# Deformable sampling with looped gathers from fixed index buffers, and one tile of four summed in two parts that TensorE's transposes add

## The chip, the cores and the metric

One core of a Trainium2 chip runs the whole kernel. The metric is device time in microseconds for one execution, four images through four layers.

## The reference

Four layers, each `x = x + conv(group_norm(x))`, on x of shape (4, 256, 56, 56) in float32. Layer 0 is an involution, layer 2 a per-pixel dynamic convolution. Layers 1 and 3 are deformable convolutions, and the change is in these two:

```python
h_im = base_y[None] + off_y        # off_y, off_x: a 3x3 convolution of x
w_im = base_x[None] + off_x
y0 = jnp.floor(h_im)
x0 = jnp.floor(w_im)
lh, lw = (h_im - y0, w_im - x0)
hh, hw = (1.0 - lh, 1.0 - lw)
sampled = (hh * hw)[:, None] * gather(y0, x0) + (hh * lw)[:, None] * gather(y0, x0 + 1) \
    + (lh * hw)[:, None] * gather(y0 + 1, x0) + (lh * lw)[:, None] * gather(y0 + 1, x0 + 1)
sampled = sampled * mask[:, None]
return jnp.einsum('nckhw,ock->nohw', sampled, dcn_w)
```

So each of 9 taps of each pixel is a weighted sum of four neighbours (corners) over 256 channels, and a 256 x 256 product per tap follows.

## The kernel before

Every engine runs its own program, loops over the four images, and waits on semaphores that it counts by hand. For each image there are two sampling stages, functions named `deform` (and `gather` on GpSimd), `which` = 0 and 1, so eight in the kernel. Ahead of each, `positions` on VectorE works out the row numbers (IDX) and the four corner weights (W4) in three calls, and the normalized image is written to a scratch tensor in device memory, pixel by pixel, so that one row of 4 KB holds the four corners of a sampling point.

A stage works on tiles of 128 pixels, GT = 4 tiles to a group, six full groups and a rest of 64 pixels. Inside a group it goes tap by tap (k = 0 to 8). One tap of a group is:

- GpSimd: four indirect DMAs (L398), one per tile, each of 128 rows of 4 KB into QUAD[k % 3]. A slot of this ring of three is free when VectorE has summed tap k - 3 (semaphore `corners`), asked for once per half, that is for each two tiles.
- ScalarE: `scale0` writes SAMP = corner 0 times its weight, four copies (L533). It does this two taps ahead, then `evacuate` copies the transposed tap k out of PSUM (L548).
- VectorE: `add_corners`, three more corners for four tiles, twelve operations "corner times weight plus SAMP" (L1120). One group late, after taps 2 and 3, `add_group` adds the finished group to XC (L1141, for the second stage L1143), and after two later taps it takes statistics (L907).
- TensorE: `turn` transposes tap k + 1 of all four tiles (L789, eight transposes), and `contract` multiplies tap k with the weights (L808, eight products 128x512), into PSUM banks 4 + 2*odd + oh, where `odd` alternates with the group. Ahead of the first product of group g it waits on `def_done`, which counts the additions of `add_group`:

```python
pe.wait_ge(def_done, b * (2 * NG * CH) + g * CH + which * NG * CH + CH)
```

`def_done` begins with a credit of CH = 2 that VectorE gives at the start. The wait thus asks that all groups up to g - 1 are added. GpSimd's gathers are written out one by one in the program (the loop over groups is unrolled), the other engines loop over pairs of groups.

Of the kernel before, what the change touches and what calls it, by code (L numbers as in the profile page):

```python
# [21 lines left out]
P = 128  # L22
# [50 lines left out]
AB_WORDS = RING * GT * C + 2 * CH * GPX + 128  # L73
# [11 lines left out]
def build(nc, x, reduce_wt, span_wt, span_br, bn, prelu, off1_wt, off1_b, dcn1_wt, dyn_wt, dyn_b,  # L85
          off3_wt, off3_b, dcn3_wt, bias3, shift, groups, sel, sel3, base, out):
    with ExitStack() as ctx:
# [38 lines left out]
        with ExitStack() as released:  # L126
# [8 lines left out]
                for r in range(RING)]  # L135
# [15 lines left out]
                 for r in range(2)]  # L151
        N9 = NQ * TAPS
# [16 lines left out]
        W4 = sb("W4", [QP, 4, N9])  # L169
        ST = sb("ST", [P, CH, NCHUNK, 6])  # L170
# [32 lines left out]
        mask_ready, pos_dve = sem("mask_ready"), sem("pos_dve")  # L203
        quad_in = [[sem(f"quad_in{r}_{f}") for f in range(2)] for r in range(RING)]
# [22 lines left out]
        def stage_at(b, which):  # L227

            return b * (2 * CORNERS) + which * CORNERS
# [12 lines left out]
        def settle(eng):  # L242


            eng.sem_inc(settled, 1)
# [9 lines left out]
        def _(sp):  # L255
# [62 lines left out]
            def image(b, more):  # L318
# [30 lines left out]
        def _(pool):  # L349
# [24 lines left out]
            def gather(b, which):  # L374

                at = stage_at(b, which)
                pool.wait_ge(pos_dve, b * (2 * N_CALL * N_POS) + which * N_CALL * N_POS + N_IDX)
                pool.wait_ge(scratch_done, b * (2 * N_SCR) + (which + 1) * N_SCR)
                settle(pool)
                for g in range(NG):  # L380
                    for k in range(TAPS):
                        tap, r = g * TAPS + k, k % RING
                        for t in range(GT if g < NFULL else 1):
                            T, half = g * GT + t, t // HALF
                            n = QP if g < NFULL else REST
                            if t % HALF == 0 and tap >= RING:

                                if tap - RING < NFULL * TAPS:
                                    pool.wait_ge(corners, at + (tap - RING) * STEPS + (STEPS - 1 + half))
                                else:  # L390
                                    pool.wait_ge(corners, at + NFULL * TAPS * STEPS + (k - RING + 1) * 3)
                                settle(pool)
                            for call, (first, _) in enumerate(CALLS):
                                if k == 0 and first > 0 and g * GT + t == max(first, g * GT):
                                    pool.wait_ge(pos_dve, b * (2 * N_CALL * N_POS)
                                                 + (which * N_CALL + call) * N_POS + N_IDX)
                                    settle(pool)
# [910 lines left out]
```

## Time and profile before

| what | us |
|---|---|
| median of 3 runs | 5845.39 |
| lowest and highest run | 5826.83, 5858.29 |
| time of the profiled execution | 5897.99 |
| its span, first to last instruction | 5896.1 |
| TensorE / VectorE / GpSimd / ScalarE busy | 4691.5 / 4630.6 / 3740.0 / 1638.6 |

Busy time counts instructions at work, not waits. All engines share the work of several stages with different limits, so these sums say little of one stage. The mean granted clock of TensorE is 0.892 of full speed.

### The profile page before, as it was taken

How to read it: one execution, taken by the hardware profiler on the slowest of the kernel's cores; microseconds unless marked ns; L12 is line 12 of the kernel's file. 1: busy time of each engine (PE TensorE's matmuls, PEld its weight loads, DVE VectorE, ACT ScalarE, POOL GpSimd, SP SyncE). 2: the span in 40 equal slices, each digit the busy share in tenths (PEclk: the TensorE clock that was granted, in tenths of full speed). 3: DMA queues.
4: the chain of work that ended last, by engine and by line, in shares of the span. 5: the costliest groups of instructions: out<-in, count | busy, mean ns of one | idle time of the engine just before them, and what ended most of it. 6: DMA issues, size and time to landing. Idle time of an engine off the chain costs nothing.

```text
span 5896.1 us, 88392 instructions
## 1 busy us (share of the span) xinstructions
PE 4691.5 (80%) x25936; PEld 3336.6 (57%) x25936; DVE 4630.6 (79%) x8201; ACT 1638.6 (28%) x3694; POOL 3740.0 (63%) x2537
## 2 busy tenths in 40 slices
PE   6987779767898777967689876897778986789767
PEld 6873348434797334934378733583348873458334
DVE  7996779677798677967689877796768977878676
ACT  1113340234111344034311134403431113430333
POOL 5875853487586675357668667535756857742676
PEclk9998889889899887989889988898889998889888
DMA  1008860688000885079700188507870028941786
GB/s 36 0 16 300 298 250 0 244 320 309 20 0 30 306 313 216 2 279 337 268 7 0 56 297 325 187 16 285 331 255 6 0 67 308 334 155 36 278 309 247
DMA packets 334309, 1038.79 MB, mean 176 GB/s; under 512 B 36442, under 2 KB 104874, under 8 KB 330925
## 3 DMA queue, kind: packets, MB, share of 16 engines
q0 software_dynamic: 254592, 924.96, 42.8%
q1 hardware_dynamic: 79404, 110.44, 5.4%
q8 instruction: 101, 1.65, 0.1%
q14 instruction: 212, 1.73, 0.1%
HBM read 968.08 MB, written 67.19 MB: 176 GB/s over the span
## 4 chain that ended last, share of the span: by engine, by line
DVE 26%; PE 26%; issue 23%; POOL 11%; DMA 9%; ACT 3%; DVEq 2%; POOLq 0%; SPq 0%; ACTq 0%
PE PS L846 11%; POOL ARENA L398 10%; DVE AB L1120 9%; DMA ARENA<-sampling_scratch,IDX 8%; PE PS L808 7%; DVE AB L993 7%; DVE DW L993 4%; PE PS L741 3%; DVE ARENA L993 2%; ACT AB L533 1%; PE PS L729 1%; DVE ST L907 1%; ACT XG L449 1%; PE PS L754 1%; PE PS L789 1%
## 5 line engine op out<-in xcount | busy, mean ns | idle before, releaser
L398 POOL DMA_INDIRECT ARENA<-sampling_scratch,IDX x1800 | 2308.1, 1282 | 1202.1 <-issue 469.6
L1120 DVE SCALAR_TENSOR_TENSOR AB<-ARENA,W,AB 128x256 f32<-128x256 f32 x5184 | 2096.2, 478 | 654.2 <-ACT AB L533 631.0
L808 PE MATMUL PS<-AB,DW 128*128 128x512 f32 (+1 forms) x4032 | 1881.2, 619 | 758.5 <-ACT AB L548 273.1
L808 PEld LDWEIGHTS PS<-AB,DW 128*128 128x128 f32 x4032 | 810.1, 225 | 1532.7 <-issue 874.9
L533 ACT ACTIVATE AB<-ARENA,W 128x256 f32<-128x256 f32 x1728 | 772.6, 501 | 1266.5 <-DMA ARENA<-sampling_scratch,IDX 1266.4
L548 ACT ACTIVATE AB<-PS 128x512 f32<-128x512 f32 (+1 forms) x1008 | 486.4, 532 | 568.1 <-PE PS L789 431.5
L789 PEld LDWEIGHTS PS<-SH,AB 128*128 128x128 f32 x3456 | 414.2, 143 | 343.0 <-issue 182.4
L360 POOL TENSOR_TENSOR LW<-ARENA,AB 118x1792 f32<-118x1792 f32 x112 | 364.1, 3251 | 325.2 <-ACT AB L477 187.6
L789 PE MATMUL PS<-SH,AB 128*128 128x128 f32 x3456 | 467.0, 278 | 111.1 <-DVE AB L1120 110.1
L993 DVE TENSOR_TENSOR ARENA<-ARENA,PS 118x1792 f32<-118x1792 f32 x224 | 441.2, 2008 | 1.7 <-ACT ARENA L455 1.7
L993 DVE TENSOR_TENSOR AB<-ARENA,PS 118x1792 f32<-118x1792 f32 x224 | 441.1, 2008 | 0.0
L993 DVE TENSOR_TENSOR DW<-ARENA,PS 118x1792 f32<-118x1792 f32 x224 | 440.8, 2006 | 0.0
L371 POOL TENSOR_TENSOR AB<-AB 118x768 f32<-118x768 f32 x224 | 408.0, 1822 | 34.8 <-DVE AB L993 17.1
L652 PE MATMUL PS<-SPW,T 128*118 128x112 f32 x3136 | 423.7, 275 | 0.0
L418 POOL TENSOR_TENSOR AB<-AB 128x448 f32<-128x448 f32 x112 | 155.6, 1390 | 395.7 <-DVE AB L1211 395.7
L652 PEld LDWEIGHTS PS<-SPW,T 128*118 128x118 f32 x3136 | 365.4, 185 | 40.4 <-issue 40.4
L455 ACT ACTIVATE ARENA<-PS 118x256 f32 (+1 forms) x136 | 51.9, 385 | 1132.0 <-PE PS L629 1131.6
L1211 DVE SCALAR_TENSOR_TENSOR AB<-PS,LB,XG 128x448 f32<-128x448 f32 x504 | 333.5, 679 | 27.2 <-PE PS L846 25.6
L846 PE MATMUL PS<-XHI,WLO 128*128 x1008 | 292.6, 372 | 31.0 <-DVE WLO L1229 31.0
L669 PE MATMUL PS<-SH,ARENA 118*128 118x118 f32 x2464 | 290.2, 264 | 4.5 <-DVE ARENA L993 2.8
L846 PE MATMUL PS<-XLO,WHI 128*128 x1008 | 291.0, 370 | 0.0
L846 PE MATMUL PS<-XHI,WHI 128*128 x1008 | 290.7, 369 | 0.0
(106 smaller groups left out, 5041.9 us busy)
## 6 DMA issues: line engine op xcount, KB each, us to landing
sampling_scratch<-ARENA SPq DMA_DIRECT2D x88, 512.0 KB
ARENA<-sampling_scratch,IDX POOLq DMA_INDIRECT x1800, 6.1
DW<-in_dcn_wt SPq DMA_DIRECT2D x8, 2304.0 KB, 8.5
XC<-in_x SPq DMA_DIRECT2D x28, 448.0 KB, 6.4
out<-XC SPq DMA_DIRECT2D x28, 448.0 KB, 5.5
LW<-in_dyn_wt SPq DMA_DIRECT2D x4, 2304.0 KB, 8.4
sampling_scratch<-ARENA SPq DMA_DIRECT2D x16, 256.0 KB
sampling_scratch<-ARENA SPq DMA_DIRECT2D x8, 384.0 KB
```

Of the source, the lines that this page charges most:

```text
L360: pool.tensor_tensor(PROD[JP].rearrange("p (n c) -> p n c", c=C // G), XPM[:, bass.ds(h0 * C, K * C)].rearrange("p (n c) -> p n c", c=C // G),
L371: pool.tensor_tensor(pr[:, 3 * C:6 * C], pr[:, 0:3 * C], pr[:, 3 * C:6 * C], ALU.add)\
L398: pool.indirect_dma_start(out=QUAD[r][t][0:n], out_offset=None, in_=quads, in_offset=bass.IndirectOffsetOnAxis(ap=IDX[0:n, T * TAPS + k:T ...
L533: last = act.activation(SAMP[k % RING][t], QUAD[k % RING][t][:, 0:C], ACT.Copy, scale=W4[:, 0, bass.ds(g * (GT * TAPS) + (t * TAPS + k), 1)])
L548: last = act.activation(SAMPT[(odd + k) % 2][h][:, 0:n], PS[:, 2 * ((odd + k) % 2) + h, 0:n], ACT.Copy)
L652: last = pe.matmul(dst, T[:, c, s].rearrange("p r w -> p (r w)")[:, K - 1 - j:K - 1 - j + IP], SPW[:, c, j * KG:(j + 1) * KG], start=False ...
L789: last = pe.transpose(PS[:, 2 * ((odd + k) % 2) + h, t * QP:(t + 1) * QP], SAMP[k % RING][t][:, h * P:(h + 1) * P], IDENT)
L808: last = pe.matmul(PS[:, 4 + 2 * odd + oh, 0:n], DW[:, h, k * C + oh * P:k * C + (oh + 1) * P], SAMPT[(odd + k) % 2][h][:, 0:n], start=(k ...
L846: last = pe.matmul(PS[:, m % DRING, 0:NPIX], w[:, h, k * C + oh * P:k * C + (oh + 1) * P], v[:, h, bass.ds(n * NPIX, NPIX)], start=(i == 0 ...
L993: dve.tensor_tensor(PROD[j].rearrange("p (n c) -> p n c", c=C // G), XPM[:, bass.ds(h0 * C, K * C)].rearrange("p (n c) -> p n c", c=C // G ...
L1120: last = dve.scalar_tensor_tensor(out=SAMP[k % RING][t], in0=QUAD[k % RING][t][:, (c + 1) * C:(c + 2) * C], scalar=W4[:, c + 1, bass.ds(g ...
L1211: dve.scalar_tensor_tensor(out=DPROD[m % DRING].rearrange("p (r w) -> p r w", w=W), in0=PS[:, m % DRING, 0:NPIX].rearrange("p (r w) -> p r ...
```

## The change

GpSimd's gathers become a loop over pairs of groups. A DMA needs a fixed address for its index column, so the 36 index columns of a group are copied by GpSimd into one of two buffers (IDXS), the next group's while the present one is at tap 5. ScalarE does the same with the weights (WS), after tap 4. Credits on two semaphores replace special cases: `corners` begins at RING*STEPS, so that the first three taps wait like all others, and `def_done` begins at 2*CH; the waits on `def_done` of VectorE and of SyncE are raised by CH, TensorE's is not. Of each four tiles the last (SPLIT) is summed in two parts: SAMP holds corners 0 and 1, a new SAMPB holds corners 2 and 3, of which corner 2 is written by ScalarE. TensorE transposes both into the same place in PSUM, the second accumulating.

```diff
+SPLIT = GT - 1
+AB_WORDS = RING * (GT + 1) * C + 2 * CH * GPX
...
         def stage_at(b, which):
 
-            return b * (2 * CORNERS) + which * CORNERS
+            return b * (2 * CORNERS) + (which * CORNERS + RING * STEPS)
...
-                    sp.wait_ge(def_done, b * (2 * NG * CH) + g * CH + NG * CH + 2 * CH)
+                    sp.wait_ge(def_done, b * (2 * NG * CH) + g * CH + NG * CH + 3 * CH)
...
+                def stage_indices(g, odd):
+
+                    pool.tensor_copy(IDXS[:, odd], IDX[:, bass.ds(g * (GT * TAPS), GT * TAPS)]).then_inc(idx_staged, 1)
+
+                def group(g, odd, more=True):
+                    pool.wait_ge(idx_staged, b * (2 * NFULL) + g + (which * NFULL + 1))
+                    settle(pool)
+                    for k in range(TAPS):
+                        r = k % RING
+                        for t in range(GT):
+                            half = t // HALF
+                            if t % HALF == 0:
+
+                                pool.wait_ge(corners, at + g * (TAPS * STEPS) + ((k - RING) * STEPS + STEPS - 1 + half))
+                                settle(pool)
+                            pool.indirect_dma_start(
+                                out=QUAD[r][t], out_offset=None, in_=quads,
+                                in_offset=bass.IndirectOffsetOnAxis(
+                                    ap=IDXS[:, odd, t * TAPS + k:t * TAPS + k + 1], axis=0),
+                            ).then_inc(quad_in[r][half], 16)
+                        if k == 5 and more:
+                            pool.wait_ge(pos_dve, pos + ((N_CALL - 1) * N_POS + N_IDX))
+                            settle(pool)
+                            stage_indices(g + 1, 1 - odd)
...
+                with pool.Fori(0, NFULL // 2 - 1) as i:
+                    group(i * 2, 0)
+                    group(i * 2 + 1, 1)
+                group(NFULL - 2, 0)
+                group(NFULL - 1, 1, more=False)
...
-                                                  scale=W4[:, 0, bass.ds(g * (GT * TAPS) + (t * TAPS + k), 1)])
+                                                  scale=WS[:, odd, 0, t * TAPS + k:t * TAPS + k + 1])
+                            if t == SPLIT:
+                                last = act.activation(SAMPB[k % RING], QUAD[k % RING][t][:, 2 * C:3 * C], ACT.Copy,
+                                                      scale=WS[:, odd, 2, t * TAPS + k:t * TAPS + k + 1])
...
+                        if k == 4 and more:
+                            stage_weights(g + 1, 1 - odd)
...
+                                dst = PS[:, 2 * ((odd + k) % 2) + h, t * QP:(t + 1) * QP]
+                                if t != SPLIT:
+                                    last = pe.transpose(dst, SAMP[k % RING][t][:, h * P:(h + 1) * P], IDENT)
+                                else:
+                                    for n, part in enumerate((SAMP[k % RING][t], SAMPB[k % RING])):
+                                        last = pe.matmul(dst, part[:, h * P:(h + 1) * P], IDENT, start=(n == 0),
+                                                         stop=(n == 1), is_transpose=True)
...
-            dve.sem_inc(def_done, CH)
+            dve.sem_inc(def_done, 2 * CH)
+            dve.sem_inc(corners, RING * STEPS)
...
+                            if t == SPLIT and c == 1:
+                                continue
+                            acc = SAMPB[k % RING] if t == SPLIT and c == 2 else SAMP[k % RING][t]
                             last = dve.scalar_tensor_tensor(
-                                out=SAMP[k % RING][t], in0=QUAD[k % RING][t][:, (c + 1) * C:(c + 2) * C],
-                                scalar=W4[:, c + 1, bass.ds(g * (GT * TAPS) + (t * TAPS + k), 1)],
-                                in1=SAMP[k % RING][t], op0=ALU.mult, op1=ALU.add)
+                                out=acc, in0=QUAD[k % RING][t][:, (c + 1) * C:(c + 2) * C],
+                                scalar=WS[:, odd, c + 1, t * TAPS + k:t * TAPS + k + 1],
+                                in1=acc, op0=ALU.mult, op1=ALU.add)
```

GpSimd, in the middle of a group (before, then of the change, at taps 5 and 6 of the first group of the loop). L389 and L398 work out the value of a wait:

```order
L398 DMA ARENA<-sampling_scratch,IDX 128x1024
L389 REGISTER_ALU
L398 DMA ARENA<-sampling_scratch,IDX 128x1024 [waits corners]
L398 DMA ARENA<-sampling_scratch,IDX 128x1024
L389 REGISTER_ALU
```

```order
L400 DMA ARENA<-sampling_scratch,IDXS 128x1024
L406 REGISTER_ALU
L387 ISA [waits pos_dve]
L387 COPY IDXS<-IDX 128x36
L398 REGISTER_ALU
L400 DMA ARENA<-sampling_scratch,IDXS 128x1024 [waits corners]
L400 DMA ARENA<-sampling_scratch,IDXS 128x1024
```

Once per group a copy now stands between two taps; the gathers and their waits are the same.

VectorE, the second half of a tap's corner sums in group 0, corners 2 and 3 (before, then of the change; L1120 is now L1178). ARENA holds the gathered rows, AB the sums:

```order
L1120 SCALAR_TENSOR_TENSOR AB<-ARENA,W4,AB 128x256 [waits corners]
L1120 SCALAR_TENSOR_TENSOR AB<-ARENA,W4,AB 128x256
L1118 REGISTER_ALU
L1120 SCALAR_TENSOR_TENSOR AB<-ARENA,W4,AB 128x256 [waits corners]
L1120 SCALAR_TENSOR_TENSOR AB<-ARENA,W4,AB 128x256
L1118 REGISTER_ALU
```

```order
L1178 SCALAR_TENSOR_TENSOR AB<-ARENA,WS,AB 128x256 [waits corners]
L1178 SCALAR_TENSOR_TENSOR AB<-ARENA,WS,AB 128x256
L1173 REGISTER_ALU
L1178 SCALAR_TENSOR_TENSOR AB<-ARENA,WS,AB 128x256 [waits corners]
L1173 REGISTER_ALU
L1178 SCALAR_TENSOR_TENSOR AB<-ARENA,WS,AB 128x256 [waits corners]
```

One sum of the twelve is gone.

TensorE, at the start of a group: the transposes of tap 1 and the first product (before, then of the change; L789 is now L837 and L840, L808 is L859):

```order
L789 MATMUL PS<-SH,AB 128x128 [waits corners]
L789 MATMUL PS<-SH,AB 128x128 x3
L802 ISA
L805 ISA [waits sampt_ready]
L808 MATMUL PS<-AB,DW 128x512 [waits def_done]
L808 MATMUL PS<-AB,DW 128x512 x3
```

```order
L837 MATMUL PS<-SH,AB 128x128 [waits corners]
L840 MATMUL PS<-SH,AB 128x128 x2
L837 MATMUL PS<-SH,AB 128x128
L840 MATMUL PS<-SH,AB 128x128 x2
L853 ISA
L856 ISA [waits sampt_ready]
L859 MATMUL PS<-AB,DW 128x512 [waits def_done]
L859 MATMUL PS<-AB,DW 128x512 x3
```

Two transposes more per tap (six in place of four for the second half), and the wait on `def_done` at the same place with the same value, on a semaphore that starts CH higher.

## Rows read from the trace of the kernel before

**Rows 1.** The page: the span, and the queue of gathers (packets, MB, share).
```profile
span 5896.1 us, 88392 instructions
q0 software_dynamic: 254592, 924.96, 42.8%
```

**Rows 2.** Groups of instructions (busy us, mean ns | idle before, releasers).
```profile
L398 POOL DMA_INDIRECT ARENA<-sampling_scratch,IDX x1800 | 2308.1, 1282 | 1202.1 <-issue 469.6
...
L808 PE MATMUL PS<-AB,DW 128*128 128x512 f32 (+1 forms) x4032 | 1881.2, 619 | 758.5 <-ACT AB L548 273.1 <-DVE XC L1143 252.2 <-DVE XC L1141 232.8
...
L1120 DVE SCALAR_TENSOR_TENSOR AB<-ARENA,W,AB 128x256 f32<-128x256 f32 x5184 | 2096.2, 478 | 654.2 <-ACT AB L533 631.0 <-issue 21.1
...
L533 ACT ACTIVATE AB<-ARENA,W 128x256 f32<-128x256 f32 x1728 | 772.6, 501 | 1266.5 <-DMA ARENA<-sampling_scratch,IDX 1266.4
...
L360 POOL TENSOR_TENSOR LW<-ARENA,AB 118x1792 f32<-118x1792 f32 x112 | 364.1, 3251 | 325.2 <-ACT AB L477 187.6 <-PE PS L669 137.6
```

**Rows 3.** Stretches of groups 1 to 5, L398 alone: first of eight, and sum.
```profile
539.78:833.03 293.25, 232.73 (x180) 0.87 0.88 323
...
sum 2370.97, POOL 1867.69; mean POOL 233.46
```

**Rows 4.** L398: duration min/median/max (ns), and time to landing.
```profile
L398 POOL DMA_INDIRECT ARENA<-sampling_scratch,IDX x1800: 885/940/10327, 466.9 to 5878.2; - x180
...
DMA to landing us min/median/max: 3.6/6.1/14.2
```

**Rows 5.** In order of time (start, duration, engine, line), VectorE and GpSimd, first stage.
```profile
492.27 14.34 DVE L1120 SCALAR_TENSOR_TENSOR AB<-ARENA,W,AB 128x256 f32<-128x256 f32 x36
...
497.10 10.32 POOL L398 DMA_INDIRECT ARENA<-sampling_scratch,IDX  x1 [15.36 <-DVE AB L1120]
...
516.64 4.84 DVE L1120 SCALAR_TENSOR_TENSOR AB<-ARENA,W,AB 128x256 f32<-128x256 f32 x12 [1.65 <-ACT AB L533]
...
519.04 0.94 POOL L398 DMA_INDIRECT ARENA<-sampling_scratch,IDX  x1 [0.30 <-issue]
```

**Rows 6.** In order of time, all engines, start of group 1's products and after.
```profile
573.90 5.68 PE L808 MATMUL PS<-AB,DW 128*128 128x512 f32 x8 [9.96 <-DVE XC L1141]
...
580.49 1.08 ACT L548 ACTIVATE AB<-PS 128x512 f32<-128x512 f32 x2 [6.23 <-PE PS L789]
...
582.51 4.84 DVE L1120 SCALAR_TENSOR_TENSOR AB<-ARENA,W,AB 128x256 f32<-128x256 f32 x12 [3.92 <-ACT AB L533]
...
587.80 4.82 DVE L1120 SCALAR_TENSOR_TENSOR AB<-ARENA,W,AB 128x256 f32<-128x256 f32 x12
...
588.92 4.52 POOL L398 DMA_INDIRECT ARENA<-sampling_scratch,IDX  x1 [0.30 <-issue]
...
593.08 5.62 DVE L1120 SCALAR_TENSOR_TENSOR AB<-ARENA,W,AB 128x256 f32<-128x256 f32 x14
...
595.06 3.66 POOL L398 DMA_INDIRECT ARENA<-sampling_scratch,IDX  x1 [0.30 <-issue]
```

**Rows 7.** Stretches: PE, PEld, DVE, ACT, POOL busy (x), PEclk, DMA share, GB/s.
```profile
520.00:540.00 20.00, 19.46 (x65) 10.03 (x64) 18.32 (x46) 10.22 (x22) 15.76 (x14) 0.92 0.98 385
599.01:631.44 32.43, 18.95 (x62) 9.75 (x62) 25.16 (x62) 14.83 (x32) 25.12 (x24) 0.86 0.98 367
```

**Rows 8.** In order of time, TensorE and GpSimd's last full gather, end of group 5.
```profile
818.82 1.04 PE L789 MATMUL PS<-SH,AB 128*128 128x128 f32 x8
819.70 3.60 PE L808 MATMUL PS<-AB,DW 128*128 128x512 f32 x8
...
830.67 2.07 POOL L398 DMA_INDIRECT ARENA<-sampling_scratch,IDX  x1 [0.30 <-issue]
...
849.38 3.70 PE L808 MATMUL PS<-AB,DW 128*128 128x512 f32 x8
```

**Rows 9.** GpSimd's groups nearest to a small copy (busy, mean ns | idle).
```profile
L351 POOL MEMSET BASE<- 128x450 f32 x1 | 0.5, 470 | 0.0
...
L418 POOL TENSOR_TENSOR AB<-AB 128x448 f32<-128x448 f32 x112 | 155.6, 1390 | 395.7 <-DVE AB L1211 395.7
```

More of the change, by code:

```diff
@@ L151, in build @@
                  for r in range(2)]
+        o += 2 * CH * GPX
+        SAMPB = [AB[0:QP, o + r * C:o + (r + 1) * C] for r in range(RING)]
         N9 = NQ * TAPS
@@ L378, in gather @@
+                pool.wait_ge(pos_dve, pos + N_IDX)
+                settle(pool)
+                stage_indices(0, 0)
                 pool.wait_ge(scratch_done, b * (2 * N_SCR) + (which + 1) * N_SCR)
                 settle(pool)
[L380 to L397, printed above, removed]
-                            pool.indirect_dma_start(
-                                out=QUAD[r][t][0:n], out_offset=None, in_=quads,
-                                in_offset=bass.IndirectOffsetOnAxis(
-                                    ap=IDX[0:n, T * TAPS + k:T * TAPS + k + 1], axis=0),
-                            ).then_inc(quad_in[r][half], 16)
@@ new lines, in gather @@
+                with pool.Fori(0, NFULL // 2 - 1) as i:
[3 more added lines that the diff above has]
+                group(NFULL - 1, 1, more=False)
+                for k in range(TAPS):
+                    if k < RING:
+                        pool.wait_ge(corners, at + (NFULL * TAPS - RING + k) * STEPS + (STEPS - 1))
+                    else:
+                        pool.wait_ge(corners, at + NFULL * TAPS * STEPS + (k - RING + 1) * 3)
+                    settle(pool)
+                    T = NQ - 1
+                    pool.indirect_dma_start(
+                        out=QUAD[k % RING][0][0:REST], out_offset=None, in_=quads,
+                        in_offset=bass.IndirectOffsetOnAxis(
+                            ap=IDX[0:REST, T * TAPS + k:T * TAPS + k + 1], axis=0),
+                    ).then_inc(quad_in[k % RING][0], 16)
@@ L525, in tap, with stage_weights, scale0 @@
                     return b * (2 * NG * TAPS) + g * TAPS + which * NG * TAPS
-                def scale0(g, k):
+                def stage_weights(g, odd):
+                    act.wait_ge(pos_dve, b * (2 * N_CALL * N_POS)
+                                + (which * N_CALL + (N_CALL if odd is not None else 1)) * N_POS)
+                    odd = odd or 0
+                    act.activation(WS[:, odd], W4[:, :, bass.ds(g * (GT * TAPS), GT * TAPS)], ACT.Copy)\
+                       .then_inc(w_staged, 1)
+                def scale0(g, k, odd):
+                    if k == 0:
+                        act.wait_ge(w_staged, b * (2 * NFULL) + g + (which * NFULL + 1))
+                        settle(act)
                     for half in range(2):
@@ L1165, in group @@
                     for k in range(TAPS):
-                        add_corners(g, k)
+                        add_corners(g, k, odd)
                         if not first:
@@ L1182, in deform @@
                         next_stats(NFULL, h)
-                dve.wait_ge(def_done, b * (2 * NG * CH) + (which + 1) * NG * CH + CH)
+                dve.wait_ge(def_done, b * (2 * NG * CH) + (which + 1) * NG * CH + 2 * CH)
             def dynamic(b):
```

25 lines of the change are left out of this document (15 added, 10 removed).

## The prediction

> **What bounds the kernel now.** I read the page first. Its costliest group is GpSimd's gathers: 1800 of them, 2308 us busy and 1202 us idle [rows 2]. They belong to the eight sampling stages (`deform`, two per image), and only those stages are touched. So next I cut each stage with the view of stretches, from the first gather of group 1 to the end of group 5's last: 180 gathers a stage, eight stages, 2371 us for 1440 gathers [rows 3]. That is 1.647 us per gather, 6.59 us per tap (a tap is four gathers) and 59.3 us per group of nine taps. GpSimd is busy for 1.297 us of the 1.647, and most of the rest is the 0.3 us of "issue" that follows each gather [rows 2, 5]. GpSimd hardly waits for data here: gathers are the pace of the stage. The median gather lasts 0.94 us, so the pace could be 1.24 us, or 5.0 us per tap. The excess of the mean of 1.282 over 0.94, times 1800, is 616 us, 77 us per stage, in a few very long gathers (up to 10.3 us) [rows 2, 4].
>
> What makes a gather long is seen when VectorE's and GpSimd's instructions are laid side by side in time. VectorE starts 36 corner sums back to back at 492.27 and ends at 506.61; the gather that starts at 497.10 lasts until 507.42, 0.81 us past the end of that run [rows 5]. The gather at 588.92 ends at 593.44, 0.82 us past VectorE's twelve sums, which end at 592.62; the one at 595.06 ends at 598.72, when the next run of fourteen ends (598.70) [rows 6]. Inside a run of twelve from 516.64 the gather at 519.04 passes at 0.94 [rows 5]. So long gathers come when VectorE works off a backlog.
>
> The Trainium skill ("SBUF — State Buffer", "two separate sides") says that VectorE and GpSimd share one pair of ports under an exclusive lock, taken by a VectorE instruction with two SBUF inputs against a GpSimd one that reads SBUF. The trace agrees that the gather waits for such sums, but also shows gathers passing inside a run.
>
> Where does the backlog come from? TensorE is idle for 9.96 us before `contract(1, 0)` at 573.90, released by the sum of group 0 into XC (L1141), which VectorE does only after taps 2 and 3 of group 1 [rows 6]. Over the kernel these waits are 485 us of idle TensorE before L808 [rows 2]. While TensorE stands there, ScalarE cannot copy the transposes out (L548 at 580.49) nor start tap 5, and VectorE has nothing from 578.6 to 582.51. Meanwhile gathers for taps 6 and 7 land. Then VectorE runs 582.5 to 598.7 with two bn_stats between, and two gathers in it cost 4.5 and 3.7 us [rows 6].
>
> **The change, part by part.**
>
> (a) The credit on `def_done` is CH larger, and TensorE's wait in `contract` keeps its value. It now asks for group g-2 instead of g-1 to be added. The wait of 9.96 us goes; the two PSUM halves (4 + 2*odd) already allow it. This is the largest part, though the diff gives it one line. What is late next is nothing on TensorE: working off its lag it runs seven taps from 819.70 to 849.38, 4.3 us each [rows 8], against 5.5 us of supply.
>
> (b) The split tile removes one corner sum of twelve per tap. VectorE starts one each 0.40 us (36 in 14.34 us [rows 5]), so 4.8 becomes 4.4 us per tap, 432 times. VectorE is not the pace, so it is not a gain of 173 us; it shortens the runs behind which gathers wait. ScalarE gets 0.40 to 0.50 us per tap more [rows 2], and works 3.1 us of 6.6 (four times 0.50 and 1.08 [rows 2, 6]), hidden. TensorE gets two more transposes per tap at 0.11 us (eight cost 0.88, from 818.82 to 819.70 [rows 8]): 4.3 + 0.2 = 4.5 us, hidden below 5.5; uncovered it would be 0.22 x 432 = 95 us.
>
> (c) The looped gathers keep number and size. Weights and indices come from small copies. ScalarE's, 144 columns per group, is hidden. GpSimd's five per stage (40 in all; the sixth lies before the stage, hidden behind VectorE's entries) are on the pace. No row shows such a copy: below it is a memset of 450 columns, 0.47 us, above it a two-input operation of 448 columns, 1.39 us [rows 9]; it may also be held like a gather, 10.3 us at worst. It reads 36 columns, so I take 0.5, with 0.3 of issue and 0.4 of being held (the mean excess of a gather is 0.34): 1.2 us. The loop's branches: VectorE and ScalarE already run such loops here, and VectorE's sums show 21 us of issue in all [rows 2]; I take nothing.
>
> The Trainium skill ("Runtime: NRT & Kernel Launch", "Instruction fetch mechanics") warns that a taken branch to a target outside the fetched window stalls for a fetch; by it each of the eight backward branches of the new loop may add one. The trace does not show it for GpSimd's own loop of products (L360), whose idle time is all put down to other engines [rows 2].
>
> The pace after: I take it from the quietest stretch, 599.01 to 631.44, where no wait of TensorE is near: 24 gathers in 32.43 us, 1.351 each, 5.41 per tap, with VectorE still at twelve sums per tap [rows 7]. VectorE's additions and statistics fall elsewhere, so 5.5. The bounds are 5.0 (four times 1.24) and today's 6.59.
> Group: 9 x 5.5 + 1.2 = 50.7 against 59.3, gain 8.6. Forty such groups: 343 us.
> Group 0: the 10.3 us gather behind VectorE's first three taps becomes 1.2 us shorter (three sums fewer), which pays for the copy. Zero.
> Tail: today TensorE, late by its wait before the group's first products, ends group 5's products at 853.08 [rows 8]. The last full gather ends at 832.74 [rows 8]; add 6.1 to land [rows 4], 1.4 for three copies of ScalarE, 3.6 for nine sums, 1.1 transposes, 1.1 copy-out, 3.4 products: 849.4. Gain 4 us, eight times 32.
> Sum: 343 + 32 = 375 us off. The profiled execution took 5898 us (span 5896.1), so 5523; it lies 0.9% above the median of the runs shown (5845.39), so times 0.9911: 5475.
>
> **The rivals.**
> 1. The transfers become the pace. In the quiet stretch the DMA engines are busy 0.98 at 367 GB/s [rows 7], and over the kernel 925 MB took 42.8% of the span [rows 1]: 2523 us over 441 taps' worth is 5.72 us per tap. At 5.7 a group is 52.5, 6.8 x 40 + 32 = 304 off, 5544. For: the share. Against: another stretch with that share carries more bytes (385 GB/s at 0.98 [rows 7]), so some of the busy time is latency. This lies in my own range.
> 2. Nothing holds the gathers any more, and they go at 5.2: group 47.5, 472 + 40 off, about 5340.
> 3. VectorE takes it back. It is then busy 4.4 + 0.3 of 5.5 us, 85% against 77% now, so a gather meets a run more often. At 6.1 per tap: 3.2 x 40 + 32 = 160 off, 5687.
> 4. TensorE's wait costs nothing today, and only the shorter runs count: 8% of 77 us, 6 per stage, 49 in all, 5797. Against: the chain in [rows 6].
> 5. Slower: with fixed operands the sums need no register work between them, VectorE's runs have no opening, and a gather never passes inside one. Then one gather per tap gets through during 4.4 us of sums and three follow, 4.4 + 3 x 1.24 = 8.1 us per tap: group 74, 15 x 40 = 600 more, near 6100. It decides from 6.7 us per tap. Against: group 0's sums have no register work between them today either (the group number is a constant), and the gather at 519.04 passes at 0.94 while the run of twelve from 516.64 goes on [rows 5].
>
> **How the numbers follow.** The forecast with rival 1: 0.52. Rival 2: 0.14, rival 3: 0.15, rival 4: 0.09, rival 5 and costlier copies (above 11 us each they eat everything): 0.10. The range from 5330 to 5700 takes the first four of these cases without rival 4, a little over 0.8. The likeliest one's own range is 5420 to 5550. About 0.5% (29 us) is what a measurement can tell from no change. Faster: all but rival 5 and slips, 0.87; within: 0.04; slower: 0.09.
>
> **What would show it.** Right: TensorE idle before its products on account of XC falls from 485 us to almost nothing; gathers' mean falls from 1.28 to about 1.07 us, with the 10.3 us one after the first twelve still there in each stage; the five middle groups take 250 to 256 us instead of 296; VectorE's sums are 4752 instead of 5184; TensorE has 864 more transposes; GpSimd's copies take about 0.5 us. Wrong: gathers still at 1.28 (rival 3 or 4), long waits of gathers for VectorE's semaphore, copies of several us, or gathers that end with VectorE's run in every tap (rival 5).

## The result, and the profile after

The changed kernel took 5513.5 us (median of 4 runs, 5507.16 to 5521.82), the kernel before, run beside it, 5848.7 us (4 runs, 5826.83 to 5858.29). The ratio is 0.9433, 95% interval 0.9401 to 0.9464: 5.7% faster, 335 us. The forecast was 5475, range 5330 to 5700. Two runs of the kernel before, 5899.71 and 5901.32 us, fell in a slower state, over 1.5% above the fastest run beside them, and no ratio or median below contains them.

Between the two profiled executions the span falls by 390.7 us, from 5896.1 [rows 1] to 5505.4. That is more than the 335 us of the medians, because the profiled execution of before lay 0.8% above its median, while that of the changed kernel lies 0.1% below its own. The page of the changed kernel, its span and the queues of the gathers and of the instruction fetches:

```profile
span 5505.4 us, 86073 instructions
q0 software_dynamic: 254592, 924.96, 44.3%
q14 instruction: 135, 1.11, 0.1%
```

Its groups of instructions (busy us, mean ns | idle before, releasers), which answer to [rows 2]. L398 is now L400 (the 72 gathers of the rest stand at a line of their own), L1120 is L1178, L808 is L859, L533 is L573:

```profile
L400 POOL DMA_INDIRECT ARENA<-sampling_scratch,IDXS x1728 | 1904.0, 1102 | 665.3 <-issue 475.2 <-DVE AB L1178 190.1
L1178 DVE SCALAR_TENSOR_TENSOR AB<-ARENA,WS,AB 128x256 f32<-128x256 f32 x4752 | 1932.4, 478 | 454.6 <-ACT AB L576 386.9 <-ACT AB L573 59.8 <-DVE W L1143 2.7
L859 PE MATMUL PS<-AB,DW 128*128 128x512 f32 (+1 forms) x4032 | 1756.6, 583 | 374.8 <-ACT AB L591 374.3
L573 ACT ACTIVATE AB<-ARENA,WS 128x256 f32<-128x256 f32 x1728 | 781.1, 500 | 1079.4 <-DMA ARENA<-sampling_scratch,IDXS 1076.8 <-ACT WS L561 1.5
L576 ACT ACTIVATE AB<-ARENA,WS 128x256 f32<-128x256 f32 x432 | 212.9, 493 | 0.0
L387 POOL COPY IDXS<-IDX 128x36 int32 (+1 forms) x48 | 15.4, 321 | 325.1 <-DVE IDX L1135 324.9
```

TensorE's wait for XC, 485 us in [rows 2], is gone from its products; what is left is the wait for ScalarE's copies of the transposed taps, 374 us against 273. The mean gather of the full groups is 1102 ns instead of 1295 (the 1282 of [rows 2] has the gathers of the rest in it). VectorE makes 432 sums fewer at the same 478 ns. GpSimd's 48 copies take 0.32 us each in the mean, and their idle time is the wait for VectorE's IDX ahead of each stage, which the gathers had before.

The stretches of groups 1 to 5, the gathers alone (us, GpSimd busy, PEclk, DMA share, GB/s), first of eight and sum, which answer to [rows 3]:

```profile
535.42:784.71 249.29, 193.26 (x180) 1.00 0.99 378
...
sum 2004.16, POOL 1543.03; mean POOL 192.88
```

The 2369 us of before (2371 in [rows 3], whose stretches end a little later) became 2004: 5.57 us per tap and 50.1 us per group, against 6.58 and 59.2. The granted clock of TensorE in these stretches went from 0.87 to 1.00 in the first of the eight. Read from the starts and ends in order of time, group 0 (first gather to the first of group 1) takes 565 us over the eight stages instead of 579, the tail (end of the last full gather to the end of the stage's products) 318 instead of 339, and all outside the stages 8 us more. So 364 us come from groups 1 to 5, 13 from group 0, 21 from the tail, less 8.

VectorE and GpSimd in order of time in the first stage, which answers to [rows 5], and a stretch of group 2 with the addition of group 1 in it, which answers to [rows 6]:

```profile
490.59 13.15 DVE L1178 SCALAR_TENSOR_TENSOR AB<-ARENA,WS,AB 128x256 f32<-128x256 f32 x33 [0.34 <-DVE W L1143]
...
495.03 9.53 POOL L400 DMA_INDIRECT ARENA<-sampling_scratch,IDXS  x1 [14.05 <-DVE AB L1178]
...
602.91 3.70 PE L859 MATMUL PS<-AB,DW 128*128 128x512 f32 x8 [0.91 <-ACT AB L591]
...
608.14 3.70 PE L859 MATMUL PS<-AB,DW 128*128 128x512 f32 x8 [0.42 <-ACT AB L591]
...
610.60 0.68 DVE L1199 TENSOR_TENSOR XC<-PS,XC 128x512 f32 x1
```

The 33 sums of the first three taps run unbroken from 490.59 to 503.74, and the gather behind them ends at 504.56, 0.82 us past the end, as before. But TensorE's products go on at 3.70 us per tap while VectorE adds the group before: the first products no longer wait for the addition (9.96 us and 5.68 us of products in [rows 6]).

### The profile page after: what moved, and what is told of

It is laid out like the page before. It is cut to its first block, busy times and chain, and to the rows that moved or that the text cites. A ratio compares the mean times of both kernels' runs of the same rounds, so it can differ in the third digit from the quotient of the medians.

```text
span 5505.4 us, 86073 instructions
## 1 busy us (share of the span) xinstructions
PE 4701.7 (85%) x26800; PEld 3377.7 (61%) x26800; DVE 4464.0 (81%) x7769; ACT 1824.0 (33%) x4174; POOL 3422.4 (62%) x2585
## 4 chain that ended last, share of the span: by engine, by line
issue 25%; DVE 23%; PE 22%; POOL 15%; DMA 10%; ACT 3%; DVEq 1%; POOLq 0%; SPq 0%; ACTq 0%
POOL ARENA L400 13%; PE PS L897 11%; DMA ARENA<-sampling_scratch,IDXS 9%; DVE AB L1045 7%; DVE AB L1178 5%; DVE DW L1045 4%; PE PS L787 3%; PE PS L859 3%; DVE ARENA L1045 2%; PE PS L775 1%; ACT XG L478 1%; PE PS L800 1%; DVE ST L959 1%; ACT AB L573 1%; DMA ARENA<-sampling_scratch,IDX 1%
## 5 line engine op out<-in xcount | busy, mean ns | idle before, releaser
L400 POOL DMA_INDIRECT ARENA<-sampling_scratch,IDXS x1728 | 1904.0, 1102 | 665.3 <-issue 475.2
L1178 DVE SCALAR_TENSOR_TENSOR AB<-ARENA,WS,AB 128x256 f32<-128x256 f32 x4752 | 1932.4, 478 | 454.6 <-ACT AB L576 386.9
L859 PE MATMUL PS<-AB,DW 128*128 128x512 f32 (+1 forms) x4032 | 1756.6, 583 | 374.8 <-ACT AB L591 374.3
L859 PEld LDWEIGHTS PS<-AB,DW 128*128 128x128 f32 x4032 | 744.6, 206 | 1119.9 <-issue 678.1
L573 ACT ACTIVATE AB<-ARENA,WS 128x256 f32<-128x256 f32 x1728 | 781.1, 500 | 1079.4 <-DMA ARENA<-sampling_scratch,IDXS 1076.8
L837 PEld LDWEIGHTS PS<-SH,AB 128*128 128x128 f32 x2592 | 330.2, 143 | 317.5 <-issue 215.1
L837 PE MATMUL PS<-SH,AB 128*128 128x128 f32 x2592 | 437.8, 278 | 91.1 <-DVE AB L1178 91.1
L840 PE MATMUL PS<-SH,AB 128*128 128x128 f32 x1728 | 316.7, 278 | 0.0
```

The costliest lines, as they stand in the source:

```text
L400: pool.indirect_dma_start(out=QUAD[r][t], out_offset=None, in_=quads, in_offset=bass.IndirectOffsetOnAxis(ap=IDXS[:, odd, t * TAPS + k:t * ...
L573: last = act.activation(SAMP[k % RING][t], QUAD[k % RING][t][:, 0:C], ACT.Copy, scale=WS[:, odd, 0, t * TAPS + k:t * TAPS + k + 1])
L837: last = pe.transpose(dst, SAMP[k % RING][t][:, h * P:(h + 1) * P], IDENT)
L859: last = pe.matmul(PS[:, 4 + 2 * odd + oh, 0:n], DW[:, h, k * C + oh * P:k * C + (oh + 1) * P], SAMPT[(odd + k) % 2][h][:, 0:n], start=(k ...
L1178: last = dve.scalar_tensor_tensor(out=acc, in0=QUAD[k % RING][t][:, (c + 1) * C:(c + 2) * C], scalar=WS[:, odd, c + 1, t * TAPS + k:t * TA ...
```

## The experiments

Two theories stood after the result. By the first, a gather is held until an unbroken run of VectorE's sums ends, and whatever shortens or opens those runs gives time: the credit, because TensorE's wait lets a backlog build, and the split, by one sum less. By the rival, part of the gain has nothing to do with held gathers: TensorE's wait costs by itself, or the DMA engines set the pace. Each kernel was timed beside the kernel before on the same chip, e1 to e4 in one sitting, e5 to e8 and e9 to e12 in two others (e5 to e8 on another chip than the other eight); the ratio is to the runs of before in the same sitting. Their medians are 5849, 5876, 5866 and 5861 us, so a difference between kernels of two sittings is open by some 0.5%, 25 us or so. "Middle" is the sum of the eight stretches of groups 1 to 5.

| kernel | us | ratio (95%) | middle, us | mean gather, ns |
|---|---|---|---|---|
| before | 5848.7 | | 2369 | 1282 |
| e2, credit alone | 5728.6 | 0.9752 (0.9717 to 0.9786) | 2249 | 1223 |
| e4, credit and split | 5564.3 | 0.9475 (0.944 to 0.951) | 2070 | 1107 |
| e3, credit and loops | 5730.1 | 0.9769 (0.9718 to 0.9821) | 2218 | 1231 |
| e1, split and loops | 5646.4 | 0.9614 (0.958 to 0.9648) | 2114 | 1106 |
| the change | 5513.5 | 0.9433 (0.9401 to 0.9464) | 2004 | 1102 |
| e5, two tiles split | 5482.6 | 0.9358 (0.9281 to 0.9434) | 1989 | 1077 |
| e6, rows of 2 KB | 5531.6 | 0.9437 (0.936 to 0.9513) | 2070 | 1152 |
| e7, e3 + memset per tap | 5514.3 | 0.9417 (0.9339 to 0.9494) | 2057 | 1090 |
| e8, change + memset | 5422.9 | 0.925 (0.9173 to 0.9327) | 1976 | 1026 |
| e9, before + memset | 5588.6 | 0.9531 (0.9466 to 0.9596) | 2130 | 1076 |
| e10, e1 + memset | 5554.6 | 0.9474 (0.9412 to 0.9535) | 2080 | 1027 |
| e11, e5 + memset | 5341.6 | 0.9113 (0.9053 to 0.9173) | 1896 | 979 |
| e12, two memsets a tap | 5392.8 | 0.9195 (0.9134 to 0.9255) | 1956 | 995 |

The mean is that of the gathers of full groups, or of all 1800 where they stand at one line (before, e2, e4, e9); over the full groups alone these four are 1295, 1234, 1113 and 1082.

### Undoing and adding one part: e1 to e4

e1 is the changed kernel with the credit and the waits of SyncE and VectorE back at their old values:

```diff
-            dve.sem_inc(def_done, 2 * CH)
+            dve.sem_inc(def_done, CH)
```

> The changed kernel with the credit on def_done back at CH, and the waits of VectorE and SyncE back with it, so that TensorE asks again for the group just before to be added; loops and split stay. Theory A (that wait makes the backlog, and the backlog holds the gathers): most of the gain goes, 5760 to 5810 us, TensorE idle before its products on account of XC again near 480 us, and the mean gather near 1.25 us. Theory B (the wait costs nothing, one sum fewer per tap is what helps): it stays near 5530 us.

It took 5646.4 us, between the two forecasts: the credit is worth 133 us by the times, 106 by the ratios, beside the two other parts. Its groups of instructions:

```profile
L400 POOL DMA_INDIRECT ARENA<-sampling_scratch,IDXS x1728 | 1911.1, 1106 | 767.4 <-issue 480.5 <-DVE AB L1178 286.9
L859 PE MATMUL PS<-AB,DW 128*128 128x512 f32 (+1 forms) x4032 | 1818.3, 602 | 500.2 <-DVE XC L1199 200.3 <-DVE XC L1201 178.4 <-ACT AB L591 121.1
```

The wait for XC is back (379 us), and the gathers are not longer for it: 1106 ns against 1102. What grew is GpSimd's idle time, from 190 to 287 us of waiting for VectorE's sums, that is for a free slot of the ring. That spoke against the first theory on the credit, which had given a mean gather near 1.25 us.

e2 is the kernel before with the larger credit, and the waits of VectorE and SyncE raised with it, and nothing else.

```diff
-            dve.sem_inc(def_done, CH)
+            dve.sem_inc(def_done, 2 * CH)
```

> The kernel before with the credit of 2*CH alone (waits of VectorE and SyncE raised by CH), no loops for the gathers, no split tile. Theory A: near 5560 us (5520 to 5620), groups of 50 to 52 us instead of 59.3. Theory B: near 5800 us.

5728.6 us, 2.5% faster than before (0.9717 to 0.9786), again between the two forecasts. Here the gathers' busy time does fall, from 2308 to 2202 us, and their idle time only from 1202 to 1182: at twelve sums a tap gathers were held less without the wait, as the first theory has it.

e3 is the changed kernel without the split.

```diff
-SPLIT = GT - 1
+SPLIT = None
```

> The changed kernel without the split: all four tiles are summed by VectorE with three sums each, 864 transposes fewer, ScalarE four copies per tap; loops and credit stay. Theory A: the split is worth little, 5540 to 5600 us, the gathers' mean between 1.10 and 1.17 us. Theory B: near 5780 us. If VectorE is the bound at 4.8 + 0.3 us per tap against GpSimd's 5.0, it also shows as fewer idle us of VectorE and not as time.

5730.1 us: without the split the change gives 2.3% (1.8 to 2.8) and not 5.7%. So the split is worth 217 us by the times and 197 by the ratios, the largest part, and again between the two forecasts. Its groups:

```profile
L400 POOL DMA_INDIRECT ARENA<-sampling_scratch,IDXS x1728 | 2127.3, 1231 | 668.1 <-issue 485.7 <-DVE AB L1178 182.4
L1178 DVE SCALAR_TENSOR_TENSOR AB<-ARENA,WS,AB 128x256 f32<-128x256 f32 x5184 | 2096.9, 477 | 511.3 <-ACT AB L573 486.5 <-issue 21.1 <-DVE W L1143 2.0
```

and the sum of its stretches of groups 1 to 5, with all engines:

```profile
sum 2217.74, PE 1741.19 PEld 892.17 DVE 1818.83 ACT 1002.89 POOL 1765.86; mean PE 217.65 PEld 111.52 DVE 227.35 ACT 125.36 POOL 220.73
```

The gathers' idle time is that of the changed kernel (668 against 665), their busy time is 223 us more. All of the split's gain is in the length of gathers. Unbroken runs of more than 20 sums (each starts before the one ahead of it ends, and nothing else stands between) number 25 in the kernel before, 19 in e3 and 8 in the changed kernel, where they are the first three taps of each stage and nothing more. In the middle VectorE is busy 1819 of 2218 us, 82%, so it is not the pace by its share. One sum less per tap takes 0.38 us of VectorE's work per tap (1819 us here to 1681 in the changed kernel, over 360 taps), and the pace falls by 0.59 us.

e4 is the kernel before with credit and split, and gathers still unrolled from IDX.

> The kernel before with the credit and the split, but the gathers still written out one by one and no copies of indices and weights. What it differs by from the changed kernel is the price of the loops: 40 copies of GpSimd at 0.32 + 0.3 us are 25 us, so 5490 us if they lie on the pace, 5513 if they are hidden. If looping helps by itself (fewer instructions to fetch) it comes out above 5520.

5564.3 us, 0.9475, above all the forecasts but the last, that looping helps by itself. Against the changed kernel's 5513.5 the loops and copies are no cost: 51 us in their favour by the times, 25 by the ratios, whose intervals overlap. Without the split they come to nothing (e3 against e2, in one sitting, 5730.1 and 5728.6). Within that sitting the split is worth 164 us beside the credit (e2 to e4), and again more than the credit's 120 to 147 alone.

### A second split tile, and half of the bytes: e5 and e6

```diff
-SPLIT = GT - 1
+SPLIT = {1: 0, 3: 1}
...
-                                if t != SPLIT:
+                                if t not in SPLIT:
```

> The changed kernel with two of the four tiles summed in two parts: ten sums per tap, 4.0 us of VectorE, ScalarE two copies more than before, TensorE four transposes more per tap (4.7 us). Theory V (what counts is whether VectorE, 4.8 + 0.3 us per tap with twelve sums and 4.7 with eleven, is slower or faster than GpSimd's free 5.0 us; once it is faster it stops working off a backlog): only a little is left, 5440 to 5500 us, mean gather from 1.10 to 1.05. Theory L (each sum taken from VectorE is worth the same, 3.4% as the first was): near 5330 us. If ScalarE or TensorE becomes the bound: above 5513.

5482.6 us: the second tile gives 31 us (44 by the ratios) where the first gave 217. The gathers' mean falls only from 1102 to 1077 ns. If each sum taken away were worth its 0.4 us of VectorE's time, the two would give the same.

```diff
-                                out=QUAD[r][t], out_offset=None, in_=quads,
+                                out=QUAD[r][t][:, 0:2 * C], out_offset=None, in_=quads[:, 0:2 * C],
...
-                                out=acc, in0=QUAD[k % RING][t][:, (c + 1) * C:(c + 2) * C],
+                                out=acc, in0=QUAD[k % RING][t][:, (c + 1) % 2 * C:((c + 1) % 2 + 1) * C]
```

> The changed kernel with each gather of the six full groups fetching only the first 2 KB of its 4 KB rows; corners 2 and 3 are summed from the places of corners 0 and 1, so the result is not the reference's, and each engine has the same instructions. Theory P (GpSimd's issue is the pace): the time stays within 1% of 5513 us, 5460 to 5520. Theory D (the DMA engines, busy 0.95 and more, are the pace): the pace falls to GpSimd's free 5.0 us per tap or less, 0.5 us x 432 = 216 us off, near 5300 us.

This kernel sums corners 2 and 3 from the places of 0 and 1, so its output is not the reference's; the instructions of each engine are the same but for the bytes of the gathers. It took 5531.6 us, 0.3% above the changed kernel, and so within the 1% of the theory that GpSimd's issue is the pace. The page's queue of the gathers:

```profile
q0 software_dynamic: 144000, 471.97, 30.2%
```

and their group:

```profile
L400 POOL DMA_INDIRECT ARENA<-sampling_scratch,IDXS x1728 | 1991.2, 1152 | 645.2 <-issue 494.0 <-DVE AB L1178 151.3
```

Half of the bytes, a share of 30% instead of 44%, a landing after 3.7 us instead of 6.1, and no gain: the tails are 31 us shorter, which fits the earlier landing, and the middle is 66 us longer. The gathers' own busy time is 87 us more (1991 against 1904), so the time is in them; why they are held more these runs don't tell. The DMA engines are not the pace. The gathers did not get shorter either, so what holds them is not on the side of the transfers. The Trainium skill ("SBUF — State Buffer", "two separate sides") says that the engines' ports and those of the DMA engines cannot contend, and that on the engines' side contention arises at the port that VectorE and GpSimd share. The trace agrees as far as it goes: with the bytes halved the mean gather takes 1152 ns against 1102.

### An opening instead of less work: e7, e8 and e12

A memset of one column by VectorE after the sums of each tap adds work and a break:

```diff
                         add_corners(g, k, odd)
+                        dve.memset(GAP[:], 0.0)
```

e7 has it with twelve sums (e3), e8 with eleven (the change).

> Twelve sums per tap (the changed kernel without the split) and after each tap's sums a memset of one column on VectorE, an instruction that reads nothing. It adds work to VectorE but ends its run of sums. Theory R (a held gather waits for the end of an unbroken run): gathers are held for 4.8 us at most, the 10 us ones are gone, mean gather from 1.23 to 1.12 or less, 5600 us or less against 5730 without the memsets. Theory V alone (VectorE's load): the same or slower than 5730.

> The changed kernel with the same memset of one column after each tap. Theory R: the gather of 9.5 us after the first twelve of each stage falls to 3 or 4 us, and with it 8 x 5 = 40 us or more of the total: 5440 to 5480 us. Theory V alone, or if a memset does not let GpSimd in: 5513 us or a few us above, with the 9.5 us gathers still there.

e7 took 5514.3 us, 216 us less than e3 (206 by the ratios), with more work for VectorE. e8 took 5422.9 us, 1.6% less than the changed kernel (1.9% by the ratios), and less than either theory had given. e7's first taps in order of time, VectorE and GpSimd:

```profile
489.82 4.09 DVE L1179 SCALAR_TENSOR_TENSOR AB<-ARENA,WS,AB 128x256 f32<-128x256 f32 x10
...
493.42 0.06 DVE L1226 MEMSET GAP<- 128x1 f32 x1
493.46 0.93 POOL L401 DMA_INDIRECT ARENA<-sampling_scratch,IDXS  x1 [14.40 <-DVE AB L1179]
493.84 4.84 DVE L1179 SCALAR_TENSOR_TENSOR AB<-ARENA,WS,AB 128x256 f32<-128x256 f32 x12
494.70 1.22 POOL L401 DMA_INDIRECT ARENA<-sampling_scratch,IDXS  x1 [0.30 <-issue]
496.22 2.86 POOL L401 DMA_INDIRECT ARENA<-sampling_scratch,IDXS  x1 [0.31 <-issue]
...
498.22 0.06 DVE L1226 MEMSET GAP<- 128x1 f32 x1
```

The memset takes 0.06 us. The gather that was held for 10.3 us passes in 0.93, and a later one, at 496.22, is held for 2.86 us, to 0.8 us past the next memset and not to the end of the third tap. This is the mechanism of the first theory, shown with the amount of work going the other way. In e7 group 0 gives 62 us and the middle 161. In e8 group 0 gives 64, eight times the 8 us of the long gather, and the middle only 28: with eleven sums the middle has no run over 20 sums left to open. It also divides the split's 217 us: with the memset in place the split is worth 91 (5514.3 to 5422.9). The other 126, more than half, is what a break of 0.06 us buys as well.

e12 has a second memset, after the third of a tap's six steps of sums.

```diff
                         last.then_inc(corners, 1)
+                        if n == 2:
+                            dve.memset(GAP[:], 0.0)
```

> The changed kernel with two memsets of one column per tap, one after the first six places of sums and one after all. Theory A (every opening lets the gather pass that waits): gathers' mean falls from 1.03 to below 1.00 us, time 5380 to 5410. Rival (a gather also waits for nothing at the openings within a tap, since VectorE's wait for ScalarE or for the ring opens the run there anyway): the same as with one memset, 5423 within 0.3%.

5392.8 us, mean gather 995 ns: 30 us less than e8, within what the first theory gave. That is near the 25 us which two sittings can differ by, but the gathers say the same:

```profile
L401 POOL DMA_INDIRECT ARENA<-sampling_scratch,IDXS x1728: 932/941/1242, 464.4 to 5343.6; - x192
```

The longest of them takes 1.24 us, where e8's takes 2.47. Openings within a tap still count.

### The wait on its own: e9, e10 and e11

> The kernel before with nothing changed but a memset of one column by VectorE after the sums of each tap (432 of them, 0.06 us each): TensorE's wait for the additions, the twelve sums and the unrolled gathers stay. Theory A (a gather is held only because VectorE's sums of several taps follow one another without an opening): the 616 us of excess over 0.94 us shrink by more than half without the split and without the credit, the long gathers of 3.7 to 10.3 us go, and the time falls by the 3.8% that the same memset gave the changed kernel with twelve sums, or more: 5600 to 5660, gathers' mean 1.10 to 1.15 us. Theory B (TensorE's wait costs its time by itself, whatever the gathers do): the wait of 10 us per group stays on the path, and the time falls by under 1.5%, 5780 or more.

e9, the kernel before with the memset alone, took 5588.6 us, 4.7% less, and a little below the 5600 to 5660 of the first theory: one instruction of 0.06 us per tap gives most of what the whole change gives. Yet TensorE's wait for XC is still 434 us there. Its gathers and its products:

```profile
L399 POOL DMA_INDIRECT ARENA<-sampling_scratch,IDX x1800 | 1936.7, 1076 | 1272.7 <-issue 465.2 <-DVE AB L1121 382.9 <-DVE W L1092 331.9
L809 PE MATMUL PS<-AB,DW 128*128 128x512 f32 (+1 forms) x4032 | 1818.4, 602 | 520.0 <-DVE XC L1144 222.0 <-DVE XC L1142 211.5 <-ACT AB L549 86.5
```

> The changed kernel with the memset after each tap, and with TensorE's old wait (the credit of CH undone). Without the memset that wait cost 133 us (5646 against 5513). Theory A (the wait costs by the unbroken run of sums that follows it, behind which gathers are held): with the memset it costs at most half of that, so at most 5490 where the kernel with memset and new wait took 5423. Theory B (the wait costs by itself: TensorE, and behind it the ring, lose its time): it costs the full 133 us again, 5550 or more, with gathers' mean as short as 1.03 us and more idle time before them.

e10, the changed kernel with memset and old wait, took 5554.6 us. The wait costs 132 us here, where the gathers are no longer for it, and 133 (106 by the ratios) without the memset. The first theory had given it at most half of that; it is refuted on the wait, and the rival holds. e10's groups:

```profile
L401 POOL DMA_INDIRECT ARENA<-sampling_scratch,IDXS x1728 | 1773.9, 1027 | 807.0 <-issue 463.6 <-DVE AB L1179 343.4
L860 PE MATMUL PS<-AB,DW 128*128 128x512 f32 (+1 forms) x4032 | 1801.9, 597 | 419.7 <-DVE XC L1200 193.5 <-DVE XC L1202 185.1 <-ACT AB L592 41.1
```

and e8's, the same kernel with the new credit:

```profile
L401 POOL DMA_INDIRECT ARENA<-sampling_scratch,IDXS x1728 | 1773.6, 1026 | 707.0 <-issue 449.5 <-DVE AB L1179 257.5
L860 PE MATMUL PS<-AB,DW 128*128 128x512 f32 (+1 forms) x4032 | 1743.5, 580 | 288.4 <-ACT AB L592 288.1
```

The gathers' busy time is the same to 0.3 us, the idle time is 100 us more. How the wait reaches GpSimd is read from e10's order of time, at the start of group 2's products:

```profile
607.65 5.29 PE L860 MATMUL PS<-AB,DW 128*128 128x512 f32 x8 [8.47 <-DVE XC L1200]
...
613.88 3.59 PE L860 MATMUL PS<-AB,DW 128*128 128x512 f32 x8
614.08 1.08 ACT L592 ACTIVATE AB<-PS 128x512 f32<-128x512 f32 x2 [5.67 <-PE PS L841]
...
615.99 0.88 DVE L1179 SCALAR_TENSOR_TENSOR AB<-ARENA,WS,AB 128x256 f32<-128x256 f32 x2 [3.88 <-ACT AB L574]
...
620.82 0.94 POOL L401 DMA_INDIRECT ARENA<-sampling_scratch,IDXS  x1 [2.94 <-DVE AB L1179]
```

TensorE stands 8.47 us, then its first tap of products takes 5.29 us, not 3.59, at a granted clock of 0.68 in this stretch against 1.00 in the next:

```profile
607.65:612.78 5.13, 5.13 (x9) 2.22 (x10) 4.39 (x12) 0.76 (x2) 4.08 (x4) 0.68 1.02 398
613.88:617.47 3.59, 3.59 (x12) 1.62 (x11) 1.17 (x3) 3.06 (x7) 2.67 (x4) 1.00 0.99 371
```

ScalarE waits 5.67 us for the transposes that come after those products, and only then makes corner 0 of a later tap; VectorE waits 3.88 us for ScalarE, and GpSimd 2.94 us for the slot that VectorE has not freed. The middle is 104 us longer than in e8, 2.6 us per group, and the tails 27. The wait and the slower products stand in every group: over the forty middle groups of e10 TensorE waits 8.9 us in the mean ahead of the first eight products, and these take 5.9 us where the later taps' take 3.6; in e8 the wait is 0.6 us and the first eight take 3.7. The granted clock of the eight middle stretches is 0.89 to 0.91 in e10 and 0.97 to 1.00 in e8. No run has the wait without the slower products behind it, so what each of the two costs is not parted.

> Two split tiles (ten sums per tap) and the memset after each tap. The two bests so far, 5483 (two splits) and 5423 (one split, memset), each left gathers' mean at 1.08 and 1.03 us. Theory A: the gathers still held are those that a tap's own sums hold, and ten instead of eleven leave 0.40 us more of openings: mean 0.98 to 1.01, time 5370 to 5405. Rival (openings are enough already; what is left is 0.94 plus 0.30 of issue and the waits for the ring): no shorter than 5423 by more than 0.3%, or longer, by ScalarE's further 0.5 us per tap.

e11, two split tiles with the memset, took 5341.6 us, 8.9% less than before and 3.1% less than the changed kernel: the best of all. It is below the 5370 to 5405 that I gave. Its gathers:

```profile
L401 POOL DMA_INDIRECT ARENA<-sampling_scratch,IDXS x1728 | 1691.8, 979 | 694.4 <-issue 463.6 <-DVE AB L1179 230.7
```

and the first of its stretches, and their sum:

```profile
528.45:763.46 235.01, 176.63 (x180) 1.00 1.02 402
...
sum 1896.11, POOL 1404.61; mean POOL 175.58
```

At 5.27 us per tap the pace nears the 5.0 of unheld gathers. The second split tile, worth 31 us alone, is worth 81 with the memset. In the gathers' rows it takes 44 us of busy time off and adds 19 of idle time without the memset, and takes off 82 and 13 with it.

## Why the prediction came out as it did

The time lies in the range, 38 us above the forecast, and the mechanism that holds the gathers was read rightly. The division of the gain was wrong: the credit was taken for too much and the split for too little, the two errors cancelled, and that the total came out so near is luck. The signs that the prediction named mostly came: no wait for XC, 4752 sums, 864 more transposes, 250.5 us per stage for the five middle groups, and a gather of 9.5 us behind the first taps; the mean gather is 1.10 us, not 1.07. None of them tells the credit's share from the split's.

**What bounds the kernel.** Right. Gathers are the pace, and most of their excess over 0.94 us (617 us in the trace of before) lies in 155 gathers of over 1.3 us, 478 us of it. e7 and e9 show that VectorE's unbroken sums hold them: a break of 0.06 us per tap gives 3.8% and 4.7%.

**Part (a), the credit.** "This is the largest part" failed. Alone it gives 2.5% (e2), beside the others 1.8% by the ratios or 133 us by the times (e1), of 5.7% or 335. The wait for XC did go, and nothing on TensorE came late in its place. The mechanism was half right: at twelve sums it lengthened gathers (106 us of busy time, e2), but beside the split it acts with the gathers no longer for it (e1, e10), by the ring, whose slots come free later, with products at a lower clock on the way; the rows show both, and no run parts them. I had the row of 5.68 us for the first products in [rows 6] and 3.60 in [rows 8], and did not ask about the difference.

**Part (b), the split.** This is the step that failed by most: "VectorE is not the pace, so it is not a gain of 173 us; it shortens the runs". It is worth 217 us beside the other parts (e3; 197 by the ratios), and 164 beside the credit alone (e4). I costed it inside the pace of 5.5 us, which I took from a quiet stretch with twelve sums. With twelve sums and no wait the pace is 6.16 us per tap (2218 us over 360, e3), not 5.4 or 5.5; the quiet stretch of 24 gathers [rows 7] stood for itself alone. That the changed kernel then shows 5.57 is the work of the split, so the forecast of 5.5 was met by luck. The two transposes more per tap seem hidden, as said: TensorE is busy for 1732 us of the middle's 2004, and e5, with two more again, is not slower. No run has the split without them.

**Part (c), copies and loops.** The sum took 1.2 us per copy, 48 in all. Between the gathers on the two sides of such a copy the trace has 0.51 us in the mean, where two gathers without one have 0.30, so a copy costs the pace 0.2 us, 8 in all; by e2, e3 and e4 the whole part costs nothing that can be measured. The Trainium skill ("Runtime: NRT & Kernel Launch", "Instruction fetch mechanics") says that a taken branch outside the fetched window stalls for a fetch. The trace shows no such stall at the gathers, whose issue time is 475 us for 1728 of them against 470 for 1800 [rows 2], and the queue of instruction fetches moved 135 packets instead of 212.

**The sum.** Group: 50.1 us with its copy, 50.7 forecast, so 364 for 343. Group 0: 13 for nothing, the held gather being 0.8 us shorter and the taps around it a little. Tail: 21 for 32. With 8 us more outside the stages that is 391 for 375. The scaling by 0.9911 then took off 48 us that weren't there: the changed kernel's profiled execution lies 0.1% below its median, and 5523 unscaled was 9.5 us off. Runs of the kernel before spread over 5810 to 5910 us in all sittings, those of the changed kernel over 15.

**The rivals.** (1) The transfers as pace, 5544: this is nearer to the measured time than 5475 is (30 us against 38), so the time could not decide; refuted by e6, and by e11, which moves 402 GB/s at a share of 1.02 where the changed kernel moves 378 at 0.99; a share near 1 was no limit. (2) Nothing holds the gathers, 5340: not this change, but e11 is that case, at 5342. (3) VectorE takes it back: not so; busy 84% of the middle against 77%, the pace is 5.57. (4) The wait costs nothing: refuted by e1 and e10. Its other half, that the shorter runs count, was true, at 217 us and not the 49 it was given. (5) Slower: gathers pass in runs still, 1.10 us in the mean. Its premise did not hold either, as a REGISTER_ALU stands between the sums of group 0 in the orders of both kernels (L1118, L1173), and its time was added up wrongly: 600 us more than 5845 is near 6445, not 6100.

## What to carry to other kernels

Where GpSimd issues gathers beside a stream of VectorE's two-input operations, look at the unbroken runs and not at the busy shares: a short instruction of another kind between them (here a memset) may be worth more than less work. Test a pace that is read from a quiet stretch against what holds it quiet, and price each part with the others both in and out. After a wait of TensorE the products may run at a lower clock as well: compare their duration with that of the same products elsewhere.

## What the runs showed of the hardware

- A memset of one column, 0.06 us, between VectorE's sums lets a held gather pass: the gather of 10.32 us [rows 5] became 0.93 us in e7. A held gather mostly ends 0.8 us after a run's last sum: of the 815 gathers of the kernel before that start in such a run with over 1.5 us of it to go, 104 take over 1.3 us, and 97 of these end 0.7 to 0.9 us after a run. But 341 pass in under 1.0 us.
- After TensorE stood 8.47 us its next eight products took 5.29 us against 3.59, at a granted clock of 0.68, a mean of its two levels of 1.2 and 2.4 GHz, and a tap later it was 1.00, that is 2.4 GHz.
- The DMA engines' share read 0.98 at 367 GB/s [rows 7], 0.99 at 378, and 1.02 at 402.
- Rows of 2 KB instead of 4 KB landed after 3.7 us instead of 6.1, and their gathers took 1.15 us of GpSimd against 1.10.

Left open: why a gather passes inside one run and is held in another; whether the memset helps as an instruction of another kind or by the moment that it takes; whether the loops give anything beside the split (25 to 51 us); and why the second split tile is worth more with the memset.
